# An attention and feed-forward block on one core: a reordered opening and ending, and a mask moved from unit 6 to unit 7

## Chip, core and metric

The kernel runs on one core of one Trainium2 chip. The metric is the device time of one execution in microseconds (us). Three runs of the kernel before gave 590.66, 590.75 and 593.74 us, with a median of 590.75 us. A profiled execution of the same kernel took 593.08 us and spans 591.3 us from its first to its last instruction; what lies around the span is 1.78 us.

## The reference, cut to what matters

x and ctx are 32 x 64 tokens of 512 channels in float32.

```python
def attn(q, k, v, Wq, bq, Wk, bk, Wv, bv, interference, amp, Wo, bo):
    ...
    qh, kh, vh = proj(q, Wq, bq), proj(k, Wk, bk), proj(v, Wv, bv)   # 16 heads, 8 channels, 4 planes
    qh, kh, vh = (t + 0.1 * amp[0] * einsum('bhsdi,hij->bhsdj', t, interference) for t in (qh, kh, vh))
    scores = einsum('bhqdm,bhkdm->bhqkm', qh, kh) / sqrt(dk)
    weights = softmax(scores, axis=3)
    out = einsum('bhqkm,bhkdm->bhqdm', weights, vh)
    return out @ Wo.T + bo

def ffn(h, W, b, A, B, gate_w, gate_b):
    ...
    scores = h @ gate_w.T + gate_b                  # picks one of the ranks 8, 16, 32, 64
    lora = stack([h @ A[:r].T @ B[:, :r].T for r in (8, 16, 32, 64)])
    return h @ W.T + b + lora[argmax(scores)]

x = x + attn(layernorm(x), ctx, ctx, ...)
x = x + ffn(layernorm(x), ...)
```

## The kernel before, in words

**Tiling.** The 32 items of the batch are worked in 8 groups of 4 items (256 tokens, two tiles of 128). A group is 8 units (u = 0 to 7); a unit is one half of one item's heads. All products are made in float32 split in two parts: ScalarE writes the rounded upper part (`_hi`), VectorE the remainder (`lo_part`, L754, `_lo`), and TensorE adds three products for each one (`three_onto`, L1056).

**One unit.** TensorE has made the scores once already (`scores_to_maximise`, L1172, into `s_max`). VectorE takes their maxima (L951, `top`), TensorE turns them (L1203, `turn`), VectorE makes `shift` from them (L960, L964), and TensorE makes the scores again less the maxima (L1216, L1217, `s_exp`); ScalarE takes the exponential (L646, `prob`). TensorE then makes the next unit's first scores. The probabilities meet `v_blk` in the next unit (`probs_v`, L1156, into `o_ps`), VectorE divides (`out_norm`, L900, L902), TensorE turns the result (L1162), ScalarE and VectorE split it (`turn_out`, `turn_lo`, into `oT`).

**Masks.** An item's keys and queries are spread over planes by a product with a mask, once for each kind of scores: GpSimd makes the rounded ones for the maxima (`round_k` L441, `round_q` L446, into `k_top`, `q_top`), VectorE the full ones for the exponential (`mask_qk`, L787 and L789, into `qk_masked`). Buffers are double; `masks(it, u)` says in which unit VectorE makes the next item's. For item 3 of a group, that is the next group's first item, the unit is u = 6 in groups 1 to 6, and u = 7 in group 0 (`ZERO`).

**Fills.** Between these steps each unit runs fills: products for the next group (c0, c1: context turned; x0, x1: normalised x turned; k0 to k3, q0, q1, v0, v1) and for the group before (o0, o1: output projection; h0, h1: the second normalisation turned; f0 to f3, xt0, xt1: feed-forward). They go to two banks of `fill` in turn, in the fixed order of the tables `PREP`, `SLOTS`, `ZERO_SLOTS` and `LAST_SLOTS`. Every engine walks the same table in program order (`do_fill`), so a late instruction holds all that stands behind it on its engine. f2 stands in unit 7 ahead of the maxima's turn, f3 behind it.

**Opening.** TensorE folds `mix` into the k, q and v weights (L1020), turns the small weights (L1027, L1031), makes the biases (L1037, L1043) into the two `fill` banks, and then runs `PREP` for group 0 (`BEFORE`): c0, c1, x0, x1, k0 to k3, q0, q1. VectorE permutes half of Wo's rows (`permute_wo`, L363) before it splits the v weights, and normalises x (`layer_norm`) before c0. GpSimd permutes the other half. Unit 0 of group 0 begins with the first scores (L1172), then two fills of Wo, then a product of the v bias (L1188).

**Ending.** In the last group (`FINAL`) and after it (`AFTER`) tile 0's feed-forward product (`out_first`, `out_second`) runs while the last unit ends; then come o1, the second normalisation of tile 1 (VectorE's chain up to `minus_mr`, then ScalarE's `ln_apply` L568), h1, tile 1's products into `s_exp`, `route` for both tiles (L798 to L818), xt0, xt1, the low-rank products (L1077, L1078) and the final sums (L824).

Of the kernel before, what the change touches and what calls it, by code (L numbers as in the profile page):

```python
# [33 lines left out]
P = 128  # L34
# [7 lines left out]
def xattn_ffn(nc, x, ctx, wq, bq, wk, bk, wv, bv, inter, amp, wo, bo, wf, bf, la, lb, gw, gb, out):  # L42
# [18 lines left out]
    WEIGHT_FILLS = 4  # L61
# [3 lines left out]
    PREP = ("c0", "c1", "x0", "x1", "k0", "k1", "k2", "k3", "q0", "q1")  # L65
# [100 lines left out]
    with ExitStack() as stack:  # L166
# [151 lines left out]
        bv_spread = sem("bv_spread")  # L318
# [206 lines left out]
        def _(act):  # L525
# [82 lines left out]
            weight(2, bqk[:], lambda b: b[:, 0:2 * KC].rearrange("p (c w) -> p w c", w=2), bank_drained[0])  # L608
            weight(3, bv_row, lambda b: b, bank_drained[1])
            act.wait_ge(bank_drained[0], 2)  # L610
            act.wait_ge(bank_drained[1], 2)
            act.sem_inc(bv_spread, 1)
# [52 lines left out]
        def _(dve):  # L665
# [13 lines left out]
            def ln_rstd(which, n, tiles=BOTH, before=0):  # L679
# [12 lines left out]
                for k in range(NEWTON):  # L692
# [9 lines left out]
            def layer_norm(which, n, src, tiles=BOTH, before=0):  # L702
                ln_stats(which, n, src, tiles)
                ln_rstd(which, n, tiles, before)
# [73 lines left out]
            for m2 in range(2):  # L778
                cols = v_blk[m2 * S:(m2 + 1) * S].rearrange("p b m h a c -> p (b m h a) c")
                nc.vector.memset(cols[:, :, VC - 2 + m2:VC - 1 + m2], 1.0).then_inc(ones_made, 1)  # L780
            dve.wait_ge(row_loaded, 16 * 3)
            dve.wait_ge(ones_made, 2)

            def mask_qk(b, par):
# [3 lines left out]
                                        chan_mask[:].unsqueeze(1).unsqueeze(3).broadcast_to([P, KC, M, S]), ALU.mult)  # L788
                nc.vector.tensor_tensor(q_par[b % 2], q_sb[par][:, :, toks].unsqueeze(2).broadcast_to([P, KC, 2, S]),  # L789
# [3 lines left out]
            def route(n):  # L793

                step = n * GATE_STEPS
                nc.vector.tensor_tensor(gate[:], xa[:, :, NR:NA],  # L798
                                        gb_row[:].unsqueeze(1).broadcast_to([P, TT, ND]), ALU.add).then_inc(gate_step, 1)
                dve.wait_ge(gate_step, step + 1)  # L800
                nc.vector.tensor_tensor(hi[:, :, 0:1], gate[:, :, 0:1], gate[:, :, 1:2], ALU.max)
                nc.vector.tensor_tensor(hi[:, :, 1:2], gate[:, :, 2:3], gate[:, :, 3:4], ALU.max).then_inc(gate_step, 1)
                dve.wait_ge(gate_step, step + 2)
                nc.vector.tensor_tensor(hi[:, :, 2:3], hi[:, :, 0:1], gate[:, :, 2:3], ALU.max)
                nc.vector.tensor_tensor(hi[:, :, 3:4], hi[:, :, 1:2], gate[:, :, 1:2], ALU.max).then_inc(gate_step, 1)
                dve.wait_ge(gate_step, step + 3)
                nc.vector.tensor_tensor(more[:, :, 0:1], hi[:, :, 3:4], gate[:, :, 0:1], ALU.is_gt)
                nc.vector.tensor_tensor(more[:, :, 1:2], hi[:, :, 1:2], hi[:, :, 0:1], ALU.is_gt)
                nc.vector.tensor_tensor(more[:, :, 2:3], gate[:, :, 3:4], hi[:, :, 2:3], ALU.is_gt).then_inc(gate_step, 1)
                dve.wait_ge(gate_step, step + 4)  # L810
                nc.vector.tensor_copy(xam[:, :, 0:RANKS[0]], xa[:, :, 0:RANKS[0]])
                for k in range(1, ND):
                    lo, up = RANKS[k - 1], RANKS[k]
                    last = nc.vector.tensor_tensor(xam[:, :, lo:up], xa[:, :, lo:up],
                                                   more[:, :, k - 1:k].broadcast_to([P, TT, up - lo]), ALU.mult)
                last.then_inc(gate_step, 1)
                dve.wait_ge(gate_step, step + 5)
                nc.vector.tensor_copy(xam_parts[:, :, 0:NR].bitcast(F32R), xam[:]).then_inc(gate_step, 1)  # L818
                dve.wait_ge(gate_step, step + 6)
                lo_part(xam_parts[:, :, NR:2 * NR], xam[:], xam_parts[:, :, 0:NR]).then_inc(routed, 1)  # L820
# [5 lines left out]
            def do_fill(it, name):  # L826
# [18 lines left out]
                if name[0] in "oO":  # L845
# [6 lines left out]
                    if it is AFTER:  # L852
                        dve.wait_ge(bank_drained[bank], it.drained(name))
                        layer_norm(1, g - 1, x1, (j,), j)
# [11 lines left out]
            for name in BEFORE.names:  # L866
                do_fill(BEFORE, name)

            dve.wait_ge(bv_spread, 1)
# [126 lines left out]
        def _(pe):  # L996
# [83 lines left out]
            def do_fill(it, name):  # L1080
# [51 lines left out]
                elif name[:2] == "xt":  # L1132
                    if j == 0:
                        pe.wait_ge(routed, g)
# [140 lines left out]
```

## Time and profile before

| | |
|---|---|
| runs | 590.66, 590.75, 593.74 us |
| the profiled execution | 593.08 us, span 591.3 us |
| granted TensorE clock, mean | 0.948 of 2.4 GHz |
| TensorE busy, products / weight loads | 524.2 us (89%) / 461.2 us (78%) |
| VectorE, ScalarE, GpSimd busy | 405.5 us (69%), 196.3 us (33%), 198.7 us (34%) |
| chain that ended last | TensorE 71%, VectorE 18%, ScalarE 7% |

Busy shares are averages over the whole span. In the middle groups TensorE is nearly always busy; the opening (the first 40 us) and the ending (the last 30 us) are chains in which engines wait for one another. What a change is worth is read in its own stretch: which wait ends last there, and what follows.

### The profile page before, as it was taken

To read this page: it belongs to the slowest core of one execution; us is meant where nothing else is said; L and a number is where in the kernel's file an instruction comes from. 1 tells how busy PE (TensorE), PEld (TensorE's weight loads), DVE (VectorE), ACT (ScalarE), POOL (GpSimd) and SP (SyncE) were. 2 spreads that over 40 slices of the span, in tenths; PEclk is the share of its full clock that TensorE was granted. 3 is DMA by queue.
4 is the path that set the end of the run, shared out by engine and by line. 5 is a ranking of instruction groups with operands and counts; after the bars stand their busy time and mean duration, and the time that the engine had idled before them with its cause. 6 is when DMAs were issued, how large, how long until landed. Compare 5 with 4: busy or idle time off the path is not lost.

```text
span 591.3 us, 13862 instructions
## 1 busy us (share of the span) xinstructions
PE 524.2 (89%) x5918; PEld 461.2 (78%) x5918; DVE 405.5 (69%) x943; ACT 196.3 (33%) x381; POOL 198.7 (34%) x296
## 2 busy tenths in 40 slices
PE   4687989799999999999989998999999998868955
PEld 4677778678987888779977897888878887757754
DVE  4952756766787678777776778667867688676642
ACT  1532333424422443154312442344215431241211
POOL 0404530425441561257042724254306613050010
PEclk9959979989999999999989999999989999997897
DMA  6720002002000200001000200120000001000000
GB/s 218 273 71 1 1 2 73 2 2 72 1 2 37 60 15 2 38 19 54 2 37 1 73 2 1 38 72 2 3 37 1 2 1 38 1 1 1 14 24 37
DMA packets 12629, 19.65 MB, mean 33 GB/s; under 512 B 3540, under 2 KB 3540, under 8 KB 12568
## 3 DMA queue, kind: packets, MB, share of 16 engines
q1 hardware_dynamic: 9928, 13.52, 6.9%
q10 hardware_dynamic: 2640, 5.24, 2.5%
q8 instruction: 47, 0.77, 0.5%
q14 instruction: 14, 0.11, 0.1%
HBM read 14.57 MB, written 4.19 MB: 32 GB/s over the span
## 4 chain that ended last, share of the span: by engine, by line
PE 71%; DVE 18%; ACT 7%; issue 2%; DMA 1%; POOL 0%; SPq 0%; DVEq 0%; POOLq 0%; ACTq 0%
PE fill L1056 38%; PE s_exp L1217 10%; PE o_ps L1156 8%; ACT prob L646 4%; PE s_exp L1216 3%; DVE qk_masked L789 3%; DVE qk_masked L787 2%; PE turn L1203 2%; DVE top L951 2%; DVE actT_lo L754 2%; DVE cT_lo L754 2%; PE turn L1162 1%; PE fill L1131 1%; PE s_max L1172 1%; DVE shift L964 1%
## 5 line engine op out<-in xcount | busy, mean ns | idle before, releaser
L646 ACT ACTIVATE prob<-s_exp 128x1024 f32<-128x1024 f32 x64 | 65.7, 1027 | 168.2 <-PE s_exp L1217 168.0
L441 POOL TENSOR_TENSOR k_top<-qk,chan_mask 128x1024 fp32r<-128x1024 f32 x32 | 69.9, 2184 | 153.7 <-ACT qk L546 140.3
L951 DVE TENSOR_REDUCE top<-s_max 128x16 f32<-128x1024 f32 x64 | 78.1, 1220 | 41.9 <-PE s_max L1172 41.9
L1217 PE MATMUL s_exp<-qk_masked 64*128 64x128 f32 x1024 | 94.1, 302 | 0.0
L1217 PEld LDWEIGHTS s_exp<-qk_masked 64*128 64x128 f32 x1024 | 80.9, 192 | 1.1
L1156 PEld LDWEIGHTS o_ps<-v_blk,prob 128*64 128x64 f32 x2048 | 66.8, 141 | 18.2 <-issue 9.6
L1156 PE MATMUL o_ps<-v_blk,prob 128*64 128x18 f32 x2048 | 73.0, 214 | 4.7 <-ACT prob L646 4.6
L1216 PE MATMUL s_exp<-shift,pick 64*128 64x128 bf16 x512 | 59.0, 221 | 6.2 <-DVE shift L964 6.1
L546 ACT ACTIVATE qk<-fill,bqk 128x256 f32<-128x256 f32 x64 | 28.6, 473 | 86.9 <-PE fill L1056 86.9
L787 DVE TENSOR_TENSOR qk_masked<-qk,chan_mask 128x1024 f32<-128x1024 f32 x32 | 46.0, 1436 | 11.6 <-ACT qk L546 11.6
L500 POOL TENSOR_TENSOR x_y<-x_y,bf_row 128x512 f32<-128x512 f32 x16 | 20.0, 1272 | 93.3 <-DVE x_y L850 70.6
L960 DVE TENSOR_SCALAR shift<-turn 128x128 bf16<-128x128 f32 x64 | 18.4, 287 | 46.4 <-PE turn L1203 46.4
L559 ACT ACTIVATE v_blk<-fill 64x256 f32<-64x256 f32 x64 | 24.8, 387 | 71.4 <-PE fill L1056 70.9
L460 POOL TENSOR_TENSOR half_vr<-rstd 128x2 f32<-128x2 f32 x39 | 13.9, 356 | 92.0 <-DVE rstd L713 89.9
L789 DVE TENSOR_TENSOR qk_masked<-qk,par_mask 128x512 f32<-128x512 f32 x32 | 44.8, 1399 | 0.0
L1216 PEld LDWEIGHTS s_exp<-shift,pick 64*128 64x128 bf16 x512 | 27.3, 97 | 20.5 <-issue 8.4
L1056 PE MATMUL fill<-cT_hi,wT_k_hi 128*128 128x256 f32 x128 | 39.0, 304 | 4.3 <-DVE cT_lo L754 3.7
L446 POOL TENSOR_TENSOR q_top<-qk,par_mask 128x512 fp32r<-128x512 f32 x32 | 40.1, 1253 | 4.1 <-ACT qk L546 4.1
L1056 PE MATMUL fill<-actT_hi,wT_q_hi 128*128 128x256 f32 x128 | 37.9, 296 | 3.2 <-DVE actT_lo L754 3.2
L964 DVE SCALAR_TENSOR_TENSOR shift<-turn,shift 8x128 bf16<-8x128 f32 x128 | 36.5, 285 | 3.1
L1056 PE MATMUL fill<-cT_hi,wT_k_lo 128*128 128x256 f32 x128 | 36.9, 289 | 0.0
L1056 PE MATMUL fill<-cT_lo,wT_k_hi 128*128 128x256 f32 x128 | 36.9, 288 | 0.0
(191 smaller groups left out, 1259.3 us busy)
## 6 DMA issues: line engine op xcount, KB each, us to landing
x_in<-in_x_dram SPq DMA_DIRECT2D x8, 512.0 KB, 3.8
c_in<-in_ctx_dram SPq DMA_DIRECT2D x8, 512.0 KB, 3.4
out_dram<-x_y SPq DMA_DIRECT2D x7, 512.0 KB, 2.7
qk<-in_L_xattn_Wk_dram ACTq DMA_DIRECT2D x1, 1024.0 KB, 4.9
qk_masked<-in_L_xattn_Wq_dram ACTq DMA_DIRECT2D x1, 1024.0 KB, 6.2
v_blk<-in_L_xattn_Wv_dram ACTq DMA_DIRECT2D x1, 1024.0 KB, 9.7
xbo_pair<-in_L_xattn_Wo_dram ACTq DMA_DIRECT2D x1, 1024.0 KB, 11.9
x_y<-in_L_ffn_W_dram ACTq DMA_DIRECT2D x1, 1024.0 KB, 14.4
```

Source lines behind the costliest of these rows:

```text
L441: nc.gpsimd.tensor_tensor(k_top[b % 2][:], k_sb[par][:, :, toks].unsqueeze(2).broadcast_to([P, KC, M, S]), chan_mask[:].unsqueeze(1).unsqu ...
L446: nc.gpsimd.tensor_tensor(q_top[b % 2][:], q_sb[par][:, :, toks].unsqueeze(2).broadcast_to([P, KC, 2, S]), par_mask[:].unsqueeze(1).unsque ...
L546: last = nc.scalar.activation(dst[:, kb, :], bank[:, kbl * GT:(kbl + 1) * GT], ACT.Identity, bias=bqk[:, w, kb:kb + 1])
L646: nc.scalar.activation(prob[:].rearrange("p a b c n -> p (a b c n)"), s_exp[:].rearrange("p a b c n -> p (a b c n)"), ACT.Exp, scale=SCALE)\
L787: nc.vector.tensor_tensor(k_chan[b % 2], k_sb[par][:, :, toks].unsqueeze(2).broadcast_to([P, KC, M, S]), chan_mask[:].unsqueeze(1).unsquee ...
L789: nc.vector.tensor_tensor(q_par[b % 2], q_sb[par][:, :, toks].unsqueeze(2).broadcast_to([P, KC, 2, S]), par_mask[:].unsqueeze(1).unsqueeze ...
L951: nc.vector.tensor_reduce(top[:, :, 0:2 * M], s_max[:].rearrange("p r k m s -> p r (k m) s"), AX.X, ALU.max)\
L964: last = nc.vector.scalar_tensor_tensor(shift[r0 + 32:r0 + 32 + 2 * M, :], turn[r0:r0 + 2 * M, 0:P], -1.0, shift[r0:r0 + 2 * M, :], ALU.mu ...
L1056: last = mm(dst, a(i_), b(j_), start=(first and n_ == 0), stop=(stop and n_ == 2))
L1156: last = mm(o_ps[a * S:(a + 1) * S, n * VC:(n + 1) * VC], prob[:, r, kbl, mp, a * S:(a + 1) * S], v_blk[:, b, mp, (half * 2 + kbl) * 2 + r ...
L1216: mm(dst, pick[rows, n:n + NE], shift[rows, :], start=True, stop=False)
L1217: last = mm(dst, k_chan[b % 2][rows, kb, 2 * mp:2 * mp + 2].rearrange("p m s -> p (m s)"), q_par[b % 2][rows, kb].rearrange("p a s -> p (a ...
```

## The change

Three things are changed. In groups 1 to 6 VectorE's mask of the next group's first item goes from unit 6 to unit 7. In the opening, the biases go behind c0 and c1, into `o_ps` and `turn` instead of the `fill` banks, k0 and k1 go ahead of x0 and x1, VectorE's permutation of Wo goes from before the v weights to behind x1, its normalisation of x from before c0 to behind c1, and in unit 0 the two Wo fills go ahead of the first scores. In the ending, tile 0's second product half goes ahead of the last probabilities and its first half behind o1, VectorE itself normalises tile 1 in one instruction (instead of `minus_mr` and ScalarE's pass), and routing goes tile by tile with tile 1's second product half between xt0 and xt1.

```diff
-    WEIGHT_FILLS = 4
+    WEIGHT_FILLS = 2
...
-    PREP = ("c0", "c1", "x0", "x1", "k0", "k1", "k2", "k3", "q0", "q1")
+    PREP = ("c0", "c1", "k0", "k1", "x0", "x1", "k2", "k3", "q0", "q1")
...
-            weight(2, bqk[:], lambda b: b[:, 0:2 * KC].rearrange("p (c w) -> p w c", w=2), bank_drained[0])
-            weight(3, bv_row, lambda b: b, bank_drained[1])
...
             for name in BEFORE.names:
-                if name == "x0":
+                if name == "k0":
+                    act.wait_ge(bias_done, 1)
+                    nc.scalar.activation(bqk[:], o_ps[:, 0:2 * KC].rearrange("p (c w) -> p w c", w=2), ACT.Copy)\
+                        .then_inc(bias_made, 1)
+                    act.wait_ge(bias_done, 2)
+                    nc.scalar.activation(bv_row, turn[:], ACT.Copy).then_inc(bias_made, 1)
+                    act.wait_ge(bias_made, 2)
+                elif name == "x0":
                     ln_apply(0, 0, x_sb, xn)
...
             for name in AFTER.names:
-                if name == "h1":
-                    ln_apply(1, NG - 1, x1, hn, (1,), 1)
                 do_fill(AFTER, name)
...
+                if scaled is not None:
+                    src, dst = scaled
+                    nc.vector.tensor_scalar(dst, src, mv[:, which, js, 0], r, ALU.subtract, ALU.mult).then_inc(normed[which], 1)
+                    return
...
             for w, name in enumerate("kqv"):
-                if name == "v":
-                    permute_wo(dve, nc.vector, 0).then_inc(wo_permuted, 1)
...
-            dve.wait_ge(x_loaded, 16)
-            layer_norm(0, 0, x_sb)
-            dve.wait_ge(tiles_zeroed, 3)
...
             for name in BEFORE.names:
+                if name == "x0":
+                    dve.wait_ge(x_loaded, 16)
+                    layer_norm(0, 0, x_sb)
...
                 do_fill(BEFORE, name)
...
+            permute_wo(dve, nc.vector, 0).then_inc(wo_permuted, 1)
...
-            for bank, count in BEFORE.last_drained(QK):
-                dve.wait_ge(bank_drained[bank], count)
-            mask_qk(0, 0)
+            for fills, step in ((QK[2:], mask_k), (QK[:2], mask_q)):
+                for bank, count in BEFORE.last_drained(fills):
+                    dve.wait_ge(bank_drained[bank], count)
+                step(0, 0)
...
-                odd = b == BG - 1 if it is ZERO else b == 1 and it.prep
+                odd = b == BG - 1 or b == 1 and it.post and it.prep
...
             for j in range(TT):
                 dve.wait_ge(ag_done, j + 1)
-                last = nc.vector.tensor_copy(xa[:, j, :], attention_bank(2 * j)[:, 0:NA])
-            last.then_inc(xa_made, 1)
-            dve.wait_ge(xa_made, 1)
-            route(NG - 1)
+                nc.vector.tensor_copy(xa[:, j, :], attention_bank(2 * j)[:, 0:NA]).then_inc(xa_made, 1)
+                dve.wait_ge(xa_made, j + 1)
+                route(NG - 1, slice(j, j + 1), j)
...
             for name in BEFORE.names:
+                if name == "k0":
+                    bias_products()
+                    pe.wait_ge(pick_made, 4)
+                    pe.wait_ge(weight_drained, 3 * KC)
                 do_fill(BEFORE, name)
...
                     if first:
+                        scores_to_maximise(0, 0)
                         pe.wait_ge(bv_summed, 1)
...
-            scores_to_maximise(0, 0)
             run_groups(iteration)
...
-            out_first(0, attention_bank(0), True).then_inc(ag_done, 1)
+            out_second(0, half_bank(1), True, True)
             probs_v(NG * UG, 1, BG - 1)
-            out_second(0, half_bank(1), True, True)
             pe.wait_ge(oT_done, NG * UG - 1)
             turn_o(NG * UG)
             do_fill(AFTER, "o1")
+            out_first(0, attention_bank(0), True).then_inc(ag_done, 1)
             do_fill(AFTER, "h1")
             pe.wait_ge(bank_drained[AFTER.bank("h1")], AFTER.drained("h1"))
             out_first(1, attention_bank(2), True).then_inc(ag_done, 1)
-            out_second(1, half_bank(3), True, True)
-            do_fill(AFTER, "xt0")
-            do_fill(AFTER, "xt1")
             for tile in range(TT):
                 name = f"xt{tile}"
+                do_fill(AFTER, name)
+                if tile == 0:
+                    out_second(1, half_bank(3), True, True)
```

What moves on the engines is shown at three places. The first is VectorE in units 6 and 7 of group 1 (the same in groups 2 to 6); `top` are the maxima of a unit, the two `qk_masked` rows are the mask, `x_y<-fill,x_y` are f2 and f3. Before:

```order
L951 TENSOR_REDUCE top<-s_max 128x2x8
L754 TENSOR_TENSOR oT_lo<-turn,oT_hi 128x2x64
L960 TENSOR_SCALAR shift<-turn 128x128
L964 SCALAR_TENSOR_TENSOR shift<-turn,shift 8x128 x2
L900 RECIPROCAL rden<-o_ps 128x16
L902 TENSOR_TENSOR o_sb<-o_ps,rden 128x128
L787 TENSOR_TENSOR qk_masked<-qk,chan_mask 128x4x256
L789 TENSOR_TENSOR qk_masked<-qk,par_mask 128x4x128
L951 TENSOR_REDUCE top<-s_max 128x2x8
L754 TENSOR_TENSOR oT_lo<-turn,oT_hi 128x2x64
L824 TENSOR_TENSOR x_y<-fill,x_y 128x512
L960 TENSOR_SCALAR shift<-turn 128x128
```

And with the change, from unit 7's maxima on:

```order
L915 RECIPROCAL rden<-o_ps 128x16
L917 TENSOR_TENSOR o_sb<-o_ps,rden 128x128
L966 TENSOR_REDUCE top<-s_max 128x2x8
L759 TENSOR_TENSOR oT_lo<-turn,oT_hi 128x2x64
L827 TENSOR_TENSOR x_y<-fill,x_y 128x512
L975 TENSOR_SCALAR shift<-turn 128x128
L979 SCALAR_TENSOR_TENSOR shift<-turn,shift 8x128 x2
L915 RECIPROCAL rden<-o_ps 128x16
L917 TENSOR_TENSOR o_sb<-o_ps,rden 128x128
L781 TENSOR_TENSOR qk_masked<-qk,chan_mask 128x4x256
L787 TENSOR_TENSOR qk_masked<-qk,par_mask 128x4x128
L827 TENSOR_TENSOR x_y<-fill,x_y 128x512
```

The mask stood between the division of unit 6 and the maxima of unit 7; now it stands between the division of unit 7 and the sum of f3.

The second place is TensorE's opening, from the turned small weights to the first products for k. Before:

```order
L1031 MATMUL fill<-ident,prob 128x128 x4
L1037 MATMUL fill<-bcol,mix 128x2 x4
L1043 MATMUL fill<-mix,bcol 128x64 x8
L1105 MATMUL fill<-ident,c_in 128x128 x8
L1109 MATMUL fill<-ident,xn 128x128 x8
L1056 MATMUL fill<-cT_hi,wT_k_hi 128x256
```

And with the change:

```order
L1045 MATMUL fill<-ident,prob 128x128 x4
L1118 MATMUL fill<-ident,c_in 128x128 x8
L1052 MATMUL o_ps<-bcol,mix 128x2 x4
L1058 MATMUL turn<-mix,bcol 128x64 x8
L1069 MATMUL fill<-cT_hi,wT_k_hi 128x256
...
L1122 MATMUL fill<-ident,xn 128x128 x8
L1069 MATMUL fill<-cT_hi,wT_k_hi 128x256
```

The context is turned ahead of the biases, and 24 products for k0 and k1 stand ahead of the turned x; 72 products for k2, k3, q0 and q1 stand behind it.

The third place is ScalarE in the opening, from c0's upper part on. Before:

```order
L540 ACTIVATE cT_hi<-fill 128x4x128 x2
L568 ACTIVATE xn<-x_in,minus_mr,rstd 128x512 x2
L540 ACTIVATE actT_hi<-fill 128x4x128 x2
L546 ACTIVATE qk<-fill,bqk 128x256 x8
```

And with the change:

```order
L541 ACTIVATE cT_hi<-fill 128x4x128 x2
L612 ACTIVATE bqk<-o_ps 128x8
L615 ACTIVATE qk_masked<-turn 128x512
L547 ACTIVATE qk<-fill,bqk 128x256 x2
L569 ACTIVATE xn<-x_in,minus_mr,rstd 128x512 x2
L541 ACTIVATE actT_hi<-fill 128x4x128 x2
```

The normalised x (`xn`) is now made only when k0 and k1 have been drained.

## Rows read from the trace of the kernel before

**Rows 1.** Timeline of TensorE, unit 7: start us, length us, what, [idle before, releaser].

```profile
178.59 0.30 PE L1203 MATMUL turn<-ident,top 128*128 128x128 f32 x1 [1.14 <-DVE oT_lo L754]
...
493.94 0.30 PE L1203 MATMUL turn<-ident,top 128*128 128x128 f32 x1 [1.14 <-DVE oT_lo L754]
```

**Rows 2.** Timeline of VectorE, group 2: the masks in units 3 and 6, then unit 7's maxima.

```profile
221.51 1.22 DVE L787 TENSOR_TENSOR qk_masked<-qk,chan_mask 128x1024 f32<-128x1024 f32 x1
222.64 0.68 DVE L789 TENSOR_TENSOR qk_masked<-qk,par_mask 128x512 f32<-128x512 f32 x1
...
235.46 1.84 DVE L787 TENSOR_TENSOR qk_masked<-qk,chan_mask 128x1024 f32<-128x1024 f32 x1
237.21 2.38 DVE L789 TENSOR_TENSOR qk_masked<-qk,par_mask 128x512 f32<-128x512 f32 x1
239.52 1.21 DVE L951 TENSOR_REDUCE top<-s_max 128x16 f32<-128x1024 f32 x1
```

**Rows 3.** Timeline of GpSimd in units 6 and 7 of group 2.

```profile
236.81 2.23 POOL L441 TENSOR_TENSOR k_top<-qk,chan_mask 128x1024 fp32r<-128x1024 f32 x1 [0.60 <-PE s_max L1172]
239.01 1.48 POOL L446 TENSOR_TENSOR q_top<-qk,par_mask 128x512 fp32r<-128x512 f32 x1
```

**Rows 4.** Chain of waits (start, length): f3's twelve products in groups 2 and 3.

```profile
241.90 1.42 PE fill L1056 x12
...
304.42 2.56 PE fill L1056 x12
```

**Rows 5.** The context: its first load's issue, and the time to landing of the first two loads.

```profile
L389 SPq DMA_DIRECT2D c_in<-in_ctx_dram x1: 368/368/368, 16.3 to 16.3; - x1
...
DMA to landing us min/median/max: 3.3/6.5/9.7
```

**Rows 6.** Chain of waits in the opening.

```profile
20.15 4.53 DVE qk L363 x8
...
28.81 1.84 PE fill L1037 x8
...
34.16 1.82 PE fill L1105 x8
...
39.95 13.81 PE fill L1056 x96
```

**Rows 7.** Windows: stretch, sum, busy (x) of PE, PEld, DVE, ACT, POOL; PEclk, DMA share, GB/s.

```profile
27.00:28.00 1.00, 0.00 (x0) 0.00 (x0) 1.00 (x4) 0.00 (x0) 0.45 (x1) 0.86 0.00 0
...
35.00:36.00 1.00, 0.97 (x5) 0.57 (x4) 0.22 (x1) 0.60 (x1) 0.00 (x0) 0.50 0.00 0
...
44.00:45.00 1.00, 1.00 (x7) 1.00 (x7) 0.00 (x0) 0.00 (x0) 0.00 (x0) 0.61 0.00 0
```

**Rows 8.** Chain of waits behind the last product of q1: GpSimd's rounding of q.

```profile
54.76 2.12 POOL q_top L446
```

**Rows 9.** Timeline of VectorE in group 0, unit 0.

```profile
60.31 0.29 DVE L960 TENSOR_SCALAR shift<-turn 128x128 bf16<-128x128 f32 x1 [0.34 <-PE turn L1203]
```

**Rows 10.** Chain of waits in the ending.

```profile
563.00 1.76 PE s_max L1056 x12
...
565.80 1.62 PE s_max L1056 x12
...
568.32 3.03 PE fill L1056 x12
...
576.28 0.17 DVE minus_mr L699
...
577.43 1.10 PE fill L1131 x4
...
579.93 3.62 PE s_exp L1056 x12
```

**Rows 11.** Timeline of TensorE at the end of group 0.

```profile
118.54 0.50 PE L1056 MATMUL fill<-wT_o_hi,oT_hi 128*128 128x512 f32 x1 [3.22 <-DVE wT_f_lo L754]
```

More of the change, by code:

```diff
@@ L677, in ln_stats, with ln_rstd @@
                     nc.vector.bn_aggr(mv[:, which, j, :], st[:, which, j, :]).then_inc(aggr_done[which], 1)
-            def ln_rstd(which, n, tiles=BOTH, before=0):
+            def ln_rstd(which, n, tiles=BOTH, before=0, scaled=None):
                 dve.wait_ge(aggr_done[which], n * TT + (tiles[-1] + 1))
@@ L773, in _, with mask_k @@
             lo_part(bT[1][:], fill[:, 1, :], bT[0][:]).then_inc(bank_drained[1], 1)
-            dve.wait_ge(x_loaded, 16)
-            layer_norm(0, 0, x_sb)
-            dve.wait_ge(tiles_zeroed, 3)
[L778 to L784, printed above, removed]
+            def mask_k(b, par):
                 toks = slice(b * S, (b + 1) * S)
@@ L791, in mask_qk, with route @@
                     .then_inc(masked, 1)
[L793 to L799, printed above, removed]
+            def mask_qk(b, par):
+                mask_k(b, par)
+                mask_q(b, par)
+            def route(n, js=slice(0, TT), before=0):
+                gate_, hi_, more_, xa_ = gate[:, js], hi[:, js], more[:, js], xa[:, js]
+                xam_, xam_parts_, tiles = xam[:, js], xam_parts[:, js], js.stop - js.start
+                step = (n + before) * GATE_STEPS
+                nc.vector.tensor_tensor(gate_, xa_[:, :, NR:NA],
+                                        gb_row[:].unsqueeze(1).broadcast_to([P, tiles, ND]), ALU.add).then_inc(gate_step, 1)
@@ L812, in route @@
                 for k in range(1, ND):
                     lo, up = RANKS[k - 1], RANKS[k]
-                    last = nc.vector.tensor_tensor(xam[:, :, lo:up], xa[:, :, lo:up],
-                                                   more[:, :, k - 1:k].broadcast_to([P, TT, up - lo]), ALU.mult)
+                    last = nc.vector.tensor_tensor(xam_[:, :, lo:up], xa_[:, :, lo:up],
+                                                   more_[:, :, k - 1:k].broadcast_to([P, tiles, up - lo]), ALU.mult)
@@ L866, in _ @@
             for name in BEFORE.names:
+                if name == "x0":
+                    dve.wait_ge(x_loaded, 16)
+                    layer_norm(0, 0, x_sb)
+                    dve.wait_ge(tiles_zeroed, 3)
+                    for m2 in range(2):
+                        cols = v_blk[m2 * S:(m2 + 1) * S].rearrange("p b m h a c -> p (b m h a) c")
+                        nc.vector.memset(cols[:, :, VC - 2 + m2:VC - 1 + m2], 1.0).then_inc(ones_made, 1)
                 do_fill(BEFORE, name)
-            dve.wait_ge(bv_spread, 1)
+            dve.wait_ge(row_loaded, 16 * 3)
+            dve.wait_ge(ones_made, 2)
+            permute_wo(dve, nc.vector, 0).then_inc(wo_permuted, 1)
+            dve.wait_ge(bias_made, 2)
             dve.wait_ge(wo_permuted, 2)
@@ L1032, in _, with bias_products @@
             last.then_inc(fill_done, 1)
-            pe.wait_ge(bias_loaded, 16 * 3)
-            bank = weight_bank(2)
-            for kb in range(KC):
-                last = mm(bank[:, 2 * kb:2 * kb + 2], mix[:, kb, :], bcol[:, 0:2, kb], start=True, stop=True)
-            last.then_inc(fill_done, 1)
-            bank = weight_bank(3).rearrange("p (f a k n) -> p f a k n", f=2, a=2, k=2)
-            for kb in range(KC):
-                turned = mix[:, kb, :].rearrange("p (r a d m) -> p a r m d", r=2, a=2, m=M)
-                for a in range(2):
-                    last = mm(bank[:, kb // 2, a, kb % 2], bcol[:, 2, kb:kb + 1].broadcast_to([P, P]), turned[:, a],
-                              start=True, stop=True)
-            last.then_inc(fill_done, 1)
-            pe.wait_ge(pick_made, 4)
-            pe.wait_ge(weight_drained, 3 * KC)
+            def bias_products():
+                pe.wait_ge(bias_loaded, 16 * 3)
+                for kb in range(KC):
+                    last = mm(o_ps[:, 2 * kb:2 * kb + 2], mix[:, kb, :], bcol[:, 0:2, kb], start=True, stop=True)
+                last.then_inc(bias_done, 1)
+                bank = turn[:].rearrange("p (f a k n) -> p f a k n", f=2, a=2, k=2)
+                for kb in range(KC):
+                    turned = mix[:, kb, :].rearrange("p (r a d m) -> p a r m d", r=2, a=2, m=M)
+                    for a in range(2):
+                        last = mm(bank[:, kb // 2, a, kb % 2], bcol[:, 2, kb:kb + 1].broadcast_to([P, P]), turned[:, a],
+                                  start=True, stop=True)
+                last.then_inc(bias_done, 1)
             def three(dst, a, b, c):
```

39 lines of the change are left out of this document (20 added, 19 removed).

## The prediction

> **What bounds the kernel now.** I read the chain of waits first: in the middle groups it lies on TensorE, with short pieces of VectorE once in a group; only the opening and the ending are chains over all engines. So a gain must come from a gap on TensorE, and the timeline of TensorE shows where the gaps are. In unit 7 of each of groups 1 to 6 it stands idle ahead of the turn of the maxima, 1.14 to 1.16 us each time (the first and the last of six are in [rows 1]); that is 6.9 us in all. The timeline of VectorE tells why: the mask of the next group's first item, made in unit 6, takes 1.84 and 2.38 us, where the same two instructions in unit 3 take 1.22 and 0.68 [rows 2]. GpSimd works on its own masks at that time [rows 3], and the second row of the slow pair ends, at 239.59, just its own 0.6 behind GpSimd's k_top, which ends at 239.04. Unit 7's maxima stand behind the mask in VectorE's order, so they are late. In groups 3 and 5 something follows: f3's twelve products, behind the gap, take 2.56 us instead of 1.42 ([rows 4] show group 3; group 5 has the same 2.56), as TensorE's granted clock falls there from 2.4 to 1.2 GHz. That is 1.14 us in each, 2.3 in all, and the median run is 2.33 us under the profiled one; I take it that these falls are not there in every run.
>
> In the opening, TensorE first waits for VectorE, which permutes Wo for 4.53 us [rows 6] before it gets to what frees the `fill` banks. Then come biases, context, x, and only at 39.95 the 96 dense products for k and q, at 13.81 us. In the ending, every step of tile 1 waits for the one before [rows 10].
>
> **The mask in unit 7.** It is taken out from ahead of unit 7's maxima and put behind unit 7's division. What stood idle is gone if nothing else is late at that place. Unit 7's first scores are there at 236.8, when GpSimd, which waited for the same scores, begins k_top [rows 3]; the maxima take 1.21 [rows 2] and end near 238.0 instead of 240.7. TensorE's own work ahead of the turn ends 1.15 before the turn does now, that is near 239.9, and finds them ready. The next thing late on VectorE would be f2's sum, but nobody waits for that in unit 7. In its new place the mask stands behind `shift` and the division, which follow the turn: f3 begins at 241.90 - 1.15 = 240.75 [rows 4], and the mask, I estimate, near 241.6. GpSimd's rounding ends at 240.49 even with VectorE in its way [rows 3], so I price the mask at 1.9 us, as in unit 3 [rows 2]. Behind it stand f3's sum (0.7, as the mask's 128x512) and unit 0's maxima, free to start near 244.2; f3 (1.42) and the second scores of unit 7 keep TensorE until about 243.8. The maxima are not wanted before o0, twelve products of the shape of o1 (3.03, [rows 10]), is done. So the mask costs nothing in its new place, and the gain is 6 x 1.15 = 6.9 us. Ends: 6.0, if each group loses 0.15 to that delay, and 6.9 + 2.3 = 9.2, if the two falls of the clock go with the gaps.
>
> **The opening.** VectorE no longer permutes Wo ahead of the v weights, so both banks are free before 26 us; c0 is now held by the context's load, issued at 16.3 and landed 9.7 later [rows 5], at 26.0. The clock fell at 27.7 (the first window of [rows 7] has a mean of 0.86), and turning x and ctx and making the narrow bias products left it at 0.50 for 8 us (the second window of [rows 7]), so I let it fall at 27.7 again. Turning c0 and c1, 1.82 at 1.2 GHz [rows 6], takes half of that, to 26.9; the biases took 5.35 (28.81 to 34.16), 0.8 of which now run at twice the rate: 4.55, to 31.5, and with the steps between about 31.8. Then k0 and k1 come at once, 8 us earlier than the first dense product does now. Their 24 products take 0.213 each at 1.2 GHz and 0.118 at 2.4, a twelfth of [rows 4]; the clock rose 4.8 us into the dense run [rows 6, 7], from 39.95 to 44.78, and I take it to rise a little before these 24 end: 4.7 us, to 36.5. Now comes the price of the order: ScalarE makes xn only after draining k1. Before it made xn after draining c1, and from c1's end (34.16 + 1.82) to the first dense product it was 3.97 us [rows 6], with x turned at 1.2 GHz in between; so TensorE now has 3.3 to 4.0 us without dense work in the middle of the run, to 40.1. The other 72 products take 8.5 us at 2.4 GHz, to 48.6. If the clock falls in that gap and takes as long to rise again as it did, 22 of them cost 2.1 more; I take half, 1.0, to 49.6 against 53.76. The gain is 4.2, between 2.0 (clock low at once, late and again: k0 at 32.1, then 5.1, 4.0 and 10.6) and 6.4 (early rise, held after: 31.8, 3.4, 3.3, 8.5).
>
> The permutation goes behind x1's remainder, near 40.5; 4.5 us, then four products for the v bias and GpSimd's `make_xbo`, which waits for the permutation, and its rounding of k: they end near 50, about when q1 has been drained. The second x load waits for `make_xbo` and so is issued near 48 instead of 38, still 9 us before unit 0 asks for it. Behind q1, GpSimd's rounding of q took 2.12 [rows 8], beside VectorE's whole mask; now only half of that mask stands beside it, and from rows of its kind (1.48 beside half a mask, [rows 3]) it may end half a microsecond earlier or more. TensorE's turned Wo moves out of the way, into the time in which q1 is drained; but VectorE, not TensorE, was due next: it waited 0.34 for the turn [rows 9]. So 0.34 for the turn and 0.6 (2.12 less 1.48) for the rounding, 0.9 at best; I take 0.6, and -0.5 (the rounding held by a late `make_xbo`) as the other end.
>
> **The ending.** Tile 0's first half (563.00, 1.76) stood ahead of the last probabilities and its second half (565.80, 1.62) behind them, ahead of their turn [rows 10]. Now the second takes the place of the first, and the first goes behind o1, where VectorE's normalisation covers it. So 1.62 us come out from ahead of the turn, but the division keeps part of this place: by my estimate 1.0 of gain is left, between 0.6 and 1.6. From `minus_mr` to h1's turn it was 1.15 us (576.28 to 577.43); now one VectorE instruction over 128x512 does it. None such is in the trace: at least 0.17, as minus_mr's own, at most 0.68, as the mask's 128x512 with two inputs [rows 2]; I take 0.4, nearer the large one's size, and 0.14 to TensorE as before. That is 0.6, between 0.3 and 0.8. The Trainium skill ("VectorE: DVE Perf Modes", section "The perf-mode tier table (the rule you actually need)") lets such an instruction on float32 in SBUF do two elements in the time of a product of two tensors' one: an estimate of 0.35, and the sum would be 0.05 better; no run here shows it yet. Routing tile 0 early and tile 1 alone leaves the same steps behind tile 1's products; I take 0.4 for the final sums coming earlier in part, between 0 and 0.9. If TensorE, kept busy longer, still has its full clock, tile 1's 3.62 would be 1.76 [rows 10]: 1.9 more, which I leave to the range. Ending: 2.0, between 0.9 and 5.2.
>
> **The sum.** 6.9 + 4.2 + 0.6 + 2.0 = 13.7. From the profiled 593.08 that is 579.4 with both falls of the clock still there, and 577.1 without them. From the median of 590.75 it is 577.05. I predict 577.0.
>
> **Rivals.**
> A. The opening gives nearly nothing. The order cuts one run of 96 dense products in two, and the gap holds only turned x, which did not raise the clock before [rows 7]. If the clock is low through most of the 72, the rounding late as well, the opening gains 1.5 instead of 4.8, and the time is 593.08 - 6.9 - 1.5 - 2.0 = 582.7. Against it: even then k0 starts 8 us earlier. The Trainium skill ("TensorE: Matmul & The Clock Gate", section "Why this matters for your kernels") warns against idle gaps between bursts of products, as they bring the lower clock back; by that this part of the change is a step the wrong way, and the time is this rival's. The trace agrees in so far as the clock fell in the gap ahead of 27.7.
> B. The wait of unit 7 comes back as another: VectorE's work is the same, and if f3's sum or the next maxima are wanted earlier than I think, the 6.9 are lost: 593.08 - 6.8 = 586.3. Against it: over 3 us of slack in the timeline.
> C. Slower. Group 0 already masks in unit 7, and there TensorE waits 3.22 us behind it [rows 11], as GpSimd's rounding stands in the same unit. If the mask met GpSimd in groups 1 to 6 too, each would lose 3.22 - 1.15 = 2.07 more: 593.08 + 12.4 - 6.8 = 598.7. It decides at the mask's start: before 240.49, on GpSimd's clock of group 2, it collides; I have it at 241.6. Group 0 differs, since its k3 is filled in unit 7 and not in unit 6.
> That the change does not do what it says can be left out: the order of VectorE's instructions shows the two rows moved in six groups.
>
> **Chances.** Forecast 0.80, A 0.12, B 0.05, C 0.03. The range goes from 572.5 (not all good ends meet) to 582.7, which takes A in and the poor ends of the forecast; B and C lie outside. Half a percent, about what a measurement of this kernel can tell from no change, is 3 us: faster than 587.8 are the forecast, A and most of B, 0.95; same 0.02, for B with a poor opening; slower 0.03.
>
> **What would show it.** Right: no idle ahead of the turn in unit 7; the mask at 1.2 and 0.7 in unit 7; dense products from about 32 us, a gap of 3 to 4 us after 24 of them, and q1's end between 47 and 52; o1 about 1 us nearer to the last probabilities. Wrong: a wait of like size in unit 7 or 0; masks that still take 2 us; q1's end after 52.

## The result, and the profile after

The changed kernel took 571.26 us (median of 4 runs, 568.77 to 577.26), the kernel before 591.44 (median of 4 beside them): ratio 0.967, 95% interval [0.963, 0.971], 20.2 us faster. The forecast was 577.0, its range 572.5 to 582.7: right direction, gain too small, the median 1.2 us below the range. The profiled execution took 569.01 us with a span of 567.2, 24.1 under that of before, at a mean granted clock of 0.973.

The opening of the changed kernel in the chain of waits (start, length); it answers to [rows 5, 6, 8]:

```profile
16.43 9.83 DMA c_in<-in_ctx_dram
...
26.39 1.06 PE fill L1118 x8
27.46 0.79 PE o_ps L1052 x8
28.25 1.87 PE turn L1058 x16
30.12 2.89 PE fill L1069 x24
...
33.50 0.71 ACT xn L569
...
36.39 10.15 PE fill L1069 x72
...
47.54 1.56 POOL q_top L447
```

Windows of the same stretch, with columns as in [rows 7]:

```profile
30.00:31.00 1.00, 1.00 (x11) 1.00 (x10) 0.76 (x5) 0.60 (x1) 0.00 (x0) 1.00 0.54 207
36.00:37.00 1.00, 0.61 (x3) 0.61 (x4) 0.99 (x3) 0.31 (x1) 0.00 (x0) 0.50 0.00 0
41.00:42.00 1.00, 1.00 (x11) 1.00 (x10) 1.00 (x3) 0.33 (x1) 1.00 (x1) 1.00 0.07 16
```

Context, biases, k0 and k1 ran at the full clock here: k0 began at 30.12, its 24 products took 2.89 us instead of the forecast 4.7, and the clock fell only in the gap behind k1. q1 ends at 46.54 instead of 53.76.

Unit 7 of group 2, on VectorE and on TensorE; it answers to [rows 1, 2]:

```profile
224.79 1.23 DVE L966 TENSOR_REDUCE top<-s_max 128x16 f32<-128x1024 f32 x1 [1.23 <-PE s_max L1189]
...
229.68 1.22 DVE L781 TENSOR_TENSOR qk_masked<-qk,chan_mask 128x1024 f32<-128x1024 f32 x1
230.81 0.68 DVE L787 TENSOR_TENSOR qk_masked<-qk,par_mask 128x512 f32<-128x512 f32 x1
231.42 0.69 DVE L827 TENSOR_TENSOR x_y<-fill,x_y 128x512 f32<-128x512 f32 x1
```

```profile
227.88 0.33 PE L1221 MATMUL turn<-ident,top 128*128 128x128 f32 x1
```

The mask takes 1.22 and 0.68, the maxima wait for TensorE and no longer for VectorE, and ahead of the turn there is no idle time. GpSimd's rounding (it answers to [rows 3]) ends before the mask begins:

```profile
226.69 1.04 POOL L447 TENSOR_TENSOR q_top<-qk,par_mask 128x512 fp32r<-128x512 f32 x1
```

The ending in the chain of waits; it answers to [rows 10]:

```profile
542.95 1.07 PE o_ps L1173 x32
...
545.85 3.04 PE fill L1069 x12
...
553.84 0.56 DVE xn L702
...
554.53 0.88 PE fill L1144 x4
...
556.82 3.61 PE s_exp L1069 x12
```

Where the time went is read from the start of VectorE's maxima (`top`), a row that stands once in each unit: its time before less its time in another kernel. Differences of these, in us, for the profile after and for four runs told of below (A: again the changed kernel; M, O, E: mask, opening or ending alone):

| stretch | after | A | M | O | E |
|---|---|---|---|---|---|
| up to unit 0 of group 0 | 7.8 | 4.9 | 2.7 | 5.3 | 2.8 |
| from there to unit 3 of group 0 | 2.9 | 2.9 | 1.3 | 2.9 | 0.0 |
| from there to unit 1 of group 7 | 10.6 | 10.7 | 10.8 | -1.5 | 0.1 |
| from there to unit 7 of group 7 | 0.2 | 0.1 | 0.2 | -0.2 | 0.0 |
| from there to the end | 2.6 | 2.7 | 0.2 | 0.0 | 1.0 |
| span | 24.1 | 21.2 | 15.1 | 6.4 | 3.8 |

The third line is the mask's, 1.2 to 1.3 in each of four groups and 2.8 and 2.7 in groups 3 and 5, where the clock no longer falls. M and E have the opening of before, and yet stand 2.7 and 2.8 earlier at unit 0, and `pool_waits` (below), which has it too, 1.7. In these three q1 ends at 51.07, 50.96 and 52.02, in the profile of before at 53.76: it is the slowest of four profiles of its own opening, and 1.7 to 2.8 us of the first line of after, A and O are not the change's.

### The profile page after: what moved, and what is told of

Same layout as the page of the kernel before. It is cut to its first block, busy times and chain, and to the rows that moved or that the text cites. A ratio compares the mean times of both kernels' runs of the same rounds, so it can differ in the third digit from the quotient of the medians.

```text
span 567.2 us, 13877 instructions
## 1 busy us (share of the span) xinstructions
PE 513.5 (91%) x5918; PEld 452.1 (80%) x5918; DVE 394.0 (69%) x957; ACT 195.4 (34%) x380; POOL 194.1 (34%) x296
## 4 chain that ended last, share of the span: by engine, by line
PE 74%; DVE 11%; ACT 7%; DMA 4%; issue 2%; POOL 0%; SPq 0%; DVEq 0%; ACTq 0%; POOLq 0%
PE fill L1069 40%; PE s_exp L1235 11%; PE o_ps L1173 9%; ACT prob L649 4%; PE s_exp L1234 3%; PE turn L1221 2%; DVE actT_lo L759 2%; PE turn L1179 2%; DMA c_in<-in_ctx_dram 2%; DMA v_blk<-in_L_xattn_Wv_dram 2%; PE s_max L1189 2%; DVE cT_lo L759 2%; PE fill L1144 1%; DVE shift L979 1%; PE s_exp L1069 1%
## 5 line engine op out<-in xcount | busy, mean ns | idle before, releaser
L442 POOL TENSOR_TENSOR k_top<-qk,chan_mask 128x1024 fp32r<-128x1024 f32 x32 | 67.9, 2122 | 133.1 <-ACT qk L547 122.0
L1234 PEld LDWEIGHTS s_exp<-shift,pick 64*128 64x128 bf16 x512 | 27.2, 96 | 20.2 <-DVE shift L979 8.2
L781 DVE TENSOR_TENSOR qk_masked<-qk,chan_mask 128x1024 f32<-128x1024 f32 x32 | 41.8, 1306 | 0.0
L447 POOL TENSOR_TENSOR q_top<-qk,par_mask 128x512 fp32r<-128x512 f32 x32 | 36.9, 1152 | 3.0 <-ACT qk L547 3.0
L1069 PE MATMUL fill<-actT_hi,wT_q_lo 128*128 128x256 f32 x128 | 36.0, 282 | 0.0
```

Source lines behind the costliest of these rows:

```text
L442: nc.gpsimd.tensor_tensor(k_top[b % 2][:], k_sb[par][:, :, toks].unsqueeze(2).broadcast_to([P, KC, M, S]), chan_mask[:].unsqueeze(1).unsqu ...
L447: nc.gpsimd.tensor_tensor(q_top[b % 2][:], q_sb[par][:, :, toks].unsqueeze(2).broadcast_to([P, KC, 2, S]), par_mask[:].unsqueeze(1).unsque ...
L781: nc.vector.tensor_tensor(k_chan[b % 2], k_sb[par][:, :, toks].unsqueeze(2).broadcast_to([P, KC, M, S]), chan_mask[:].unsqueeze(1).unsquee ...
L1069: last = mm(dst, a(i_), b(j_), start=(first and n_ == 0), stop=(stop and n_ == 2))
L1234: mm(dst, pick[rows, n:n + NE], shift[rows, :], start=True, stop=False)
```

## The experiments

**The three parts.** Each was put alone on the kernel before.

Mask alone (`mask_only`):

```diff
-                odd = b == BG - 1 if it is ZERO else b == 1 and it.prep
+                odd = b == BG - 1 or b == 1 and it.post and it.prep
```

> The kernel before with the mask moved to unit 7 in groups 1 to 6 and nothing else. My theory: the six idle times ahead of the turn go, 1.15 each, with 0.1 of late VectorE work behind them, and TensorE's clock no longer falls in unit 7 of groups 3 and 5, because there is no gap any more: 7.6 + 3.0 = 10.6 us, 580.8 against 591.4. Rival 1: the two falls of the clock come and go from execution to execution, whatever the gap; then the mask is worth 6.9 to 7.6, 583.8 to 584.5. Rival 2: a part of the gap only closes because group 0 ends earlier; then under 6 us, over 585.4.

Measured: 578.89 against 590.93, ratio 0.980 [0.976, 0.983], 12 us (10 to 14). The profile has 10.8 in the groups, and TensorE has its full clock from 125 to 500 us. Rivals 1 and 2 fall.

Opening alone (`open_only`): all edits of the diff up to unit 0, among them

```diff
-    WEIGHT_FILLS = 4
+    WEIGHT_FILLS = 2
-    PREP = ("c0", "c1", "x0", "x1", "k0", "k1", "k2", "k3", "q0", "q1")
+    PREP = ("c0", "c1", "k0", "k1", "x0", "x1", "k2", "k3", "q0", "q1")
...
+                    bias_products()
...
+            permute_wo(dve, nc.vector, 0).then_inc(wo_permuted, 1)
...
+                        scores_to_maximise(0, 0)
```

> The kernel before with the opening of the change alone (masks and ending as before). My theory: TensorE waits 2.5 us instead of 5.6 ahead of the turned context, its clock stays at 2.4 GHz up to the gap behind k1, unit 0's first maxima come about 7.8 us earlier and unit 1's 8.3: 8.3 us, or 10.7 if the fall of the clock in group 0 (75.5 to 82.3 before) stays away too, 580.7 to 583.1. Rival 1, my forecast's own step: the clock falls ahead of the turned context in this execution and the opening is worth 4.8, 586.6. Rival 2: the fall in group 0 is not tied to the opening; the profile then shows it though the first maxima are 8 us earlier.

Measured: 584.67, ratio 0.989 [0.986, 0.992], 6.3 us (4.5 to 8.2). In its profile the clock fell near 28, as rival 1 has it, and unit 0 was 5.3 earlier; the fall of group 0 was not there. With the old masks, the falls in unit 7 were there, at 298 and 424, and one more at 233.

Ending alone (`end_only`): all edits of the diff in the last unit and `AFTER`, among them

```diff
-            out_first(0, attention_bank(0), True).then_inc(ag_done, 1)
+            out_second(0, half_bank(1), True, True)
             probs_v(NG * UG, 1, BG - 1)
-            out_second(0, half_bank(1), True, True)
...
             do_fill(AFTER, "o1")
+            out_first(0, attention_bank(0), True).then_inc(ag_done, 1)
...
+                        layer_norm(1, g - 1, x1, (j,), j, (x1[:, j, :], hn[:, j, :]))
...
+                route(NG - 1, slice(j, j + 1), j)
```

> The kernel before with the ending of the change alone. My theory: o1 begins 0.7 nearer to the last probabilities, the normalisation of tile 1 is one VectorE instruction of 0.56 instead of two steps, the rest is the final sums: 2.0 to 2.6 us, 588.8 to 589.4. Rival 1: the gain belongs to a clock that stands differently in the ending once the rest is earlier; alone it is worth 0 to 1 us. Rival 2: the first half behind o1 keeps TensorE's clock up and tile 1's products take half: 4 us or more, under 587.4.

Measured: 590.09, ratio 0.998 [0.996, 1.001], 0.8 us, not told from nothing. In its profile o1's twelve products took longer than the 3.04 of the changed kernel, as the clock fell there:

```profile
564.49 4.46 PE fill L1058 x12
...
573.90 0.56 DVE xn L699
```

The ten profiles with the new ending fall into two kinds. In six, o1's products take 3.03 to 3.05 us, and the stretch from unit 7 of group 7 to the end is 2.4 to 2.7 shorter than before; in four (`end_only`, `k_all_first`, `zero_fills_first`, `bias_first`) they take 4.46 to 4.55, and it is 0.8 to 1.0 shorter. Why the clock falls there in some was not found.

The three gains add up to 19.1 us. The changed kernel beside them gained 19.0:

> The changed kernel once more, for a second profile of it. Theory: the opening's clock is set by what TensorE does ahead of it, so it stands at 2.4 GHz up to the gap behind k1 again, first maxima within 0.5 of 49.7, and the time is 569 to 573. Rival: the opening's clock comes out differently from execution to execution of the same program; this profile then shows a fall at another place, the first maxima 1 to 4 us later, and the times spread from 569 to 577 as the four shown do.

Measured: 571.93, ratio 0.968 [0.964, 0.973]. Its opening, in the chain of waits, one window, and VectorE's last step of the normalisation:

```profile
26.22 1.06 PE fill L1118 x8
27.28 0.79 PE o_ps L1052 x8
28.07 2.83 PE turn L1058 x16
30.90 5.03 PE fill L1069 x24
...
35.95 0.47 ACT qk L547
36.43 0.71 ACT xn L569
...
39.32 10.16 PE fill L1069 x72
```

```profile
30.00:31.00 1.00, 1.00 (x6) 1.00 (x6) 0.73 (x5) 0.07 (x1) 0.00 (x0) 0.50 0.32 121
```

```profile
32.83 0.16 DVE L704 SCALAR_TENSOR_TENSOR minus_mr<-mv,rstd 128x2 f32<-128x2 f32 x1
```

The program is the same, and here the clock is at 1.2 GHz from about 28.7 to 35.5: the rival was right. ScalarE begins to drain k1 at 35.95, and `xn`, for which VectorE had been ready since 32.99, begins only behind that, at 36.43. A third profile:

> The changed kernel again, with more runs, as the measure for the three that follow. Theory, from the first two profiles: the clock of the opening differs between executions of this program; in most it falls near 28 as forecast and the first maxima come about 5 us earlier than in the profile of before, in few it stays at 2.4 GHz up to the gap behind k1 and they come about 8 us earlier. So the times spread from 568.5 to 577, median 570.5 to 573. Rival: the first profile is the rule and the second the exception; then this profile has its first maxima within 0.5 of 49.7.

Measured: 572.21, ratio 0.967 [0.965, 0.970]; unit 0's maxima come 4.9 us earlier, the clock fell at 28.7. Two of three profiles have the forecast's fall; of the three, the first is the exception.

**Why the mask was slow** (`pool_waits`): the kernel before, with the mask left in unit 6 and GpSimd made to wait for it.

```diff
                     pool.wait_ge(scores_done, g * UG + 2 * (BG - 1))
+                    if it is not ZERO:
+                        pool.wait_ge(masked, (g + 1) * BG + 1)
                     round_qk(0, 1 - it.parity)
```

> The kernel before with one wait more: in groups 1 to 6 GpSimd begins its rounding of the next group's first item only when VectorE has made its mask of it, which stays in unit 6. Theory: the mask was slow because both engines worked at once; alone it takes 1.2 and 0.7 and ends near 237.4 on group 2's clock of before, the maxima are in time, the idle time goes and the falls of the clock in unit 7 with it: as much as the mask in unit 7 alone, 10 to 12 us, 579 to 581. Rival: the mask is slow in unit 6 for another reason, or is late whatever it takes, as it stands ahead of the maxima; then the idle time stays and the gain is under 3 us.

Measured: 580.52 against 590.72, ratio 0.982 [0.979, 0.986], 10.2 us, and 10.6 in the groups by the profile. VectorE in units 6 and 7 of group 2:

```profile
232.44 1.22 DVE L789 TENSOR_TENSOR qk_masked<-qk,chan_mask 128x1024 f32<-128x1024 f32 x1
233.57 0.68 DVE L791 TENSOR_TENSOR qk_masked<-qk,par_mask 128x512 f32<-128x512 f32 x1
234.18 1.22 DVE L953 TENSOR_REDUCE top<-s_max 128x16 f32<-128x1024 f32 x1
```

So not the place but the company cost the time.

**The opening's steps.** Permutation back ahead of the v weights (`permute_early`; on the changed kernel, as all that follow):

```diff
             for w, name in enumerate("kqv"):
+                if name == "v":
+                    permute_wo(dve, nc.vector, 0).then_inc(wo_permuted, 1)
...
-            permute_wo(dve, nc.vector, 0).then_inc(wo_permuted, 1)
```

> The changed kernel with VectorE's permutation of Wo back ahead of the v weights. Theory: TensorE waits ahead of the turned context for about 5 us instead of 2.5, since the banks come free near 29 instead of 26.3; the opening loses 2.5 to 3 us, and as there is more idle time the clock is low through the biases, k0 and k1 in this execution too: 573.5 to 575 against 571.5. Rival: something else (biases, the turn of x) sets the end of the opening, and it costs under 1 us.

Measured: 574.43, ratio 0.972 [0.968, 0.975], 2.2 to 3.2 us above the medians of the changed kernel, whose intervals it still meets. The profile, of the slowest of its four runs, shows TensorE idle for 5.47 ahead of the context, where the changed kernel's profiles have 2.5:

```profile
28.74 1.97 PE L1119 MATMUL fill<-ident,c_in 128*128 128x128 f32 x8 [5.47 <-DVE wT_f_lo L759]
```

x ahead of k again (`x_first`; the biases then come ahead of x0):

```diff
-    PREP = ("c0", "c1", "k0", "k1", "x0", "x1", "k2", "k3", "q0", "q1")
+    PREP = ("c0", "c1", "x0", "x1", "k0", "k1", "k2", "k3", "q0", "q1")
...
             for name in BEFORE.names:
-                if name == "k0":
+                if name == "x0":
                     bias_products()
```

> The changed kernel with x0 and x1 ahead of k0 and k1, the biases still behind c1. Theory: TensorE then waits from the biases' end (29.9) to the normalised x (34.3 as now, when VectorE's chain ends), and all 96 products follow from 36.4 on, 24 of which stood ahead of that gap: 2.9 us later at 2.4 GHz, up to 5 with the clock low at first: 574 to 576.5. Rival: the long dense run in one piece keeps its clock and the gap behind k0 and k1 no longer costs anything, 571 to 573.

Measured: 576.16, ratio 0.974 [0.972, 0.977], some 4 us worse than the 572.21 beside it. Its profile is of the fastest of its six runs (574.13): beside the second profile of the changed kernel it is 0.7 later at unit 0 and 2.2 at unit 3, where the clock fell at 65. The chain shows what x0 waits for when no k stands in the way, VectorE's `minus_mr`:

```profile
32.70 0.17 DVE minus_mr L703
...
32.96 0.82 ACT xn L569
...
36.41 13.71 PE fill L1068 x96
```

All k ahead of x (`k_all_first`; ScalarE makes `xn` behind k1):

```diff
-    PREP = ("c0", "c1", "k0", "k1", "x0", "x1", "k2", "k3", "q0", "q1")
+    PREP = ("c0", "c1", "k0", "k1", "k2", "k3", "x0", "x1", "q0", "q1")
...
-                elif name == "x0":
+                elif name == "k2":
                     ln_apply(0, 0, x_sb, xn)
```

> The changed kernel with all four k fills ahead of x0 and x1, not two. Theory: VectorE's normalisation of x, not ScalarE's order, is what x0 waits for (minus_mr ends at 33.2, k1's last product at 32.7); with 24 more products in that wait the gap behind them is 2.7 us instead of 3.4 plus the piece of k2 that ran at half rate. q1 ends 1.5 to 2.3 us earlier, GpSimd's rounding takes part of it back: 0.5 to 2 us faster than the changed kernel, 569.5 to 571. Rival: the permutation and make_xbo start later, behind x1, GpSimd's rounding of k and q comes after q1 by as much, and nothing or a loss is left: 571.5 to 573.

Measured: 577.45 (571.21 to 577.82), ratio 0.973 [0.967, 0.980]: no gain, and likely a loss. The gap was 2.7 us as expected, but the products ahead of it met the low clock:

```profile
32.22 7.91 PE fill L1069 x48
...
42.84 7.50 PE fill L1069 x48
```

**Two things left over.** In group 0 the mask still meets GpSimd, and TensorE waits 3.22 us as in [rows 11]. `zero_fills_first` puts that mask behind the remainders:

```diff
-                    masks(it, u)
+                    late = it is ZERO and u == UG - 1
+                    if not late:
+                        masks(it, u)
                     for name in it.slots[1][u]:
                         do_fill(it, name)
+                    if late:
+                        masks(it, u)
```

> The changed kernel with VectorE's mask in unit 7 of group 0 behind the remainders of Wf2 and Wf3, not ahead of them. There the mask still meets GpSimd's rounding (1.84 and 2.38 us) and TensorE waits 3.22 us for the banks. Theory: o0 of group 1 begins 3 us earlier and the clock does not fall behind it; the maxima of the next unit come no earlier than now, so about 1 us of wait comes back: 2.5 to 3.5 us faster than the changed kernel, 568 to 569. Rival: the mask, now later, meets GpSimd's next rounding and the next unit's maxima wait as long as the banks did: under 1 us, 570.5 to 571.5.

Measured: 571.96, ratio 0.967 [0.965, 0.970]: no different from the changed kernel. From unit 7 of group 0 to unit 6 of group 1 the profile gains 3.7, but the clock fell twice in group 0 and once more in the ending.

`bias_first` puts the bias products into the 2.5 us ahead of c0:

```diff
+            bias_products()
             for name in BEFORE.names:
                 if name == "k0":
-                    bias_products()
...
             for name in BEFORE.names:
-                if name == "k0":
+                if name == "c0":
                     act.wait_ge(bias_done, 1)
```

> The changed kernel with the bias products ahead of c0, in the time in which TensorE waits for the context. Theory: 2.5 us of idle time are filled with work that stood behind c0 and c1; k0 can begin 0.9 us earlier (when c1's remainder is made, 29.0 instead of 29.9), and with less idle time ahead of c0 the clock stays at 2.4 GHz up to the gap behind k1 in more executions: 1 to 3 us faster than the changed kernel, median 568.5 to 570.5. Rival: narrow bias products do not count as work for the clock (they did not hold or raise it before), the clock falls near 28 as often: 0 to 1 us.

Measured: 571.28, ratio 0.964 [0.961, 0.967]; 0.9 us, and the interval meets that of the changed kernel. Its profile has the low clock from 29 to 33 only, and unit 0's maxima 8.9 us earlier than before; but group 0 lost 1.6 of it again to a fall at 59.9. The profile is of the slowest of the six runs (573.06): its ending, too, is one of those with a fall under o1.

Both edits together (`bias_and_zero`):

> The kernel of the run bias_first with group 0's mask behind the remainders of Wf2 and Wf3 as well. Theory: group 0's end gains 3.7 us as in the profile of the run zero_fills_first, and what that run lost again (falls of the clock at 61.5 to 65.5, 72 to 75.5 and near 546) was that execution's; so 2 to 4 us faster than bias_first, 565.5 to 568. Rival: those falls are tied to the edit, and it is equal to bias_first within 1 us.

Measured: 566.19 (563.43 to 572.39), ratio 0.956 [0.953, 0.959], some 6 us under the 572.21 beside it: the fastest of all. The opening, then VectorE at group 0's end and TensorE's turn behind it:

```profile
28.91 4.61 PE fill L1073 x24
...
36.90 8.83 PE fill L1073 x72
```

```profile
104.68 1.28 DVE L759 TENSOR_TENSOR wT_f_lo<-fill,wT_f_hi 128x512 fp32r<-128x512 f32 x2
105.87 2.49 DVE L781 TENSOR_TENSOR qk_masked<-qk,chan_mask 128x1024 f32<-128x1024 f32 x1
108.29 1.53 DVE L787 TENSOR_TENSOR qk_masked<-qk,par_mask 128x512 f32<-128x512 f32 x1
```

```profile
111.29 0.30 PE L1225 MATMUL turn<-ident,top 128*128 128x128 f32 x1 [1.21 <-DVE oT_lo L759]
```

The mask still meets GpSimd (2.49 and 1.53), but behind the remainders (`wT_f_lo`): the 3.22 us ahead of the output projection are gone, and 1.21 stand ahead of the next turn instead. The fall of the clock that all three profiles of the changed kernel have there, near 107 to 114, is gone as well; together the profile gains the same 3.7 as `zero_fills_first`.

## Why the prediction was partly wrong

**The mask: right in kind, and the step that failed is in its price.** No idle time, a mask of 1.2 and 0.7, GpSimd done before it (at 227.73, with the mask at 229.68: 1.95 us apart, where I had 1.1). What failed is "I take it that these falls are not there in every run". I put the 2.33 us between the profiled execution and the median down to the falls of the clock in groups 3 and 5, and so counted no gain from them. But every profile with the old mask has them (before, `open_only`, `end_only`), and none of the eleven in which mask and rounding are kept apart has any from 125 to 500 us. The 2.33 lay most likely in the opening, where three other profiles with nothing changed there were 1.7 to 2.8 ahead; no profile is of the median run itself, so this is argued and not shown. The term was 6.9 and measures 12.0 alone (10 to 14), 10.6 by the profile: 7.6 for six gaps of about 1.25, 3.0 for the clock. With 10.6 in place of 6.9 the sum would have been 17.4 and the time 573.35, inside the range.

That VectorE's instruction is held by GpSimd's was read from [rows 2, 3], and `pool_waits` shows it. The Trainium skill ("SBUF — State Buffer", section "Who interferes with whom") says that a VectorE instruction with two SBUF inputs contends with a GpSimd instruction that reads SBUF, as the port pair they share is an exclusive lock. The trace agrees: the 2.38 of [rows 2] end 0.55 behind `k_top`'s end in [rows 3], and alone the instruction takes 0.68.

**The opening: right in most of its steps in two profiles of three, a little too small.** Forecast and second profile: biases done 31.8 and 30.9; 24 products in 4.7 and 5.03; gap 3.3 to 4.0 and 3.4 (35.93 to 39.32); 72 products in 9.5 and 10.16; q1's end 49.6 and 49.47. The first profile kept its clock and ended q1 at 46.54, 7.2 earlier than before; my "early rise" bound came near to that, and its four terms add up to 47.0, so to 6.8 and not the 6.4 I wrote. That 4.2 fits is in part luck: it was counted from the slowest of four profiles of the old opening. Against the other three, q1's end at 49.47 is 1.5 to 2.6 earlier. By medians the opening is worth 6.3 against 4.2 + 0.6. 2.9 us more lie in group 0, 2.4 of them where before had a fall at 75.5 to 82.3 that the three profiles of the changed kernel lack; I had not counted it. `k_all_first` and `bias_and_zero` have falls in that place, so I can't show that it belongs to this opening: that stays open. `xn` did wait for ScalarE to drain k1, as I had it, where the clock was low: in the second profile it began 3.4 us behind VectorE's `minus_mr` (32.99 and 36.43), in the third as much. In the first, with k1's products done at 33.01, ScalarE's order cost little: `x_first`, with no k in the way, has `minus_mr` end at 32.87 and `xn` begin at 32.96, against 33.50.

**The ending: too large alone.** 2.0 forecast, 0.8 measured alone, 2.6 in the profile after. The difference is a fall of the clock that I had not counted: o1's products take 4.46 in `end_only` and 3.04 after. o1 came 0.7 nearer to the last probabilities (1.83 us behind them, 2.52 before), not 1.0; VectorE's one instruction took 0.56, not 0.4. The estimate of 0.35 from the Trainium skill ("VectorE: DVE Perf Modes", section "The perf-mode tier table (the rule you actually need)") is further off; the measurement decides. The hope that tile 1's products run at the full clock (1.76) failed: 3.61.

**The rivals.** A fell: the opening alone gives 6.3, and cutting the dense run pays, by 4 us in the medians of `x_first`. The Trainium skill ("TensorE: Matmul & The Clock Gate", section "Why this matters for your kernels") warns of idle gaps between bursts. The rows agree in so far as the clock did fall in the gap behind k1 in all three profiles; 24 products moved out from behind the wait were worth more than that. B and C fell with the turn of unit 7 that has no idle time.

By the measured terms, 12.0 + 6.3 + 0.8 = 19.1; the 5.4 that my 13.7 lacked are 5.1 of the mask and 1.5 of the opening, less 1.2 of the ending.

## What to carry to other kernels

The price of a gap on TensorE is the gap and what the clock does behind it, so both go into the sum if the fall stands behind the gap in the profile. Before a difference between a profile and a median is put down to one place, look at a second profile of the same program: here three more profiles put it in the opening and not in the middle groups. Where an instruction takes half again as long as its like elsewhere, keep its partner on the other engine away, by order or by a wait; either gave over 10 us here.

## What the runs showed of the hardware that was not expected

One program's opening ran with its clock at 1.2 GHz from 28.7 to 35.5 us in two executions, and at 2.4 GHz there in a third, with q1's end 2.9 us apart. And an edit that took 3.7 us out of group 0's end (`zero_fills_first`) left the median where it was, while with `bias_first` beside it, itself worth 0.9, it gave 6. Of the 5.3 us between these two kernels' profiles, 2.1 arise before unit 0 and 2.9 from unit 1 of group 7 on, where `zero_fills_first` has the clock low for longer (522 to 530 against 520 to 524) and once more under o1; why the falls came with the one kernel and not with the other was not found.
